# Four fields of 32 samples to a gather, tiles in four chunks, and the last second-layer contraction in column quarters

**Profiler page.** One profiled execution on the slowest core, in us unless ns is written; L12 is line 12 of the kernel. 1 busy time (PEld: TensorE's weight loads), 2 busy tenths in 40 slices (PEclk: granted clock), 3 DMA queues, 4 the chain that ended last, 5 costly groups with the idle time before them and its releaser, 6 DMA issues.

```text
span 174.4 us, 3226 instructions
## 1 busy us (share of the span) xinstructions
PE 161.8 (93%) x1324; PEld 150.0 (86%) x1324; DVE 74.1 (43%) x185; ACT 76.6 (44%) x192; POOL 106.5 (61%) x110
## 2 busy tenths in 40 slices
PE   6699989999789989999998999999899799998995
PEld 6566658998779879989998998999899689998993
DVE  6983652969912406662060295403305870000011
ACT  2067882435454660545546054545613364441021
POOL 4877787778977777777777777777777710000000
PEclk9999999999978999999999999999999999999999
DMA  5991001000001010100001100010011000000000
GB/s 125 347 288 17 11 13 17 13 13 17 4 8 15 15 32 11 15 15 15 11 19 20 24 15 15 11 19 12 15 32 15 11 9 6 0 0 21 0 0 0
DMA packets 6537, 5.44 MB, mean 31 GB/s; under 512 B 3097, under 2 KB 5849, under 8 KB 6394
## 3 DMA queue, kind: packets, MB, share of 16 engines
q1 hardware_dynamic: 3194, 3.52, 6.7%
q0 software_dynamic: 3328, 1.71, 6.5%
HBM read 4.93 MB, written 0.00 MB: 28 GB/s over the span
## 4 chain that ended last, share of the span: by engine, by line
POOL 55%; PE 19%; issue 17%; DVE 3%; DMA 3%; ACT 1%; POOLq 1%
POOL gathered L216 55%; PE bank L243 4%; PE bank L265 3%; PE bank L250 3%; PE bank L233 2%; DMA gathered<-in_tbl,ids_sb 2%; PE bank L295 2%; DVE xy L536 2%; DMA ids_sb<-in_ids 1%; PE bank L271 1%; DVE prodx L527 1%; POOLq L60 1%; PE bank L283 1%; PE bank L279 1%; PE bank L287 1%
## 5 line engine op out<-in xcount | busy, mean ns | idle before, releaser
L216 POOL DMA_INDIRECT gathered<-in_tbl,ids_sb x104 | 105.8, 1017 | 33.0 <-issue 31.4
L243 PE MATMUL bank<-xdiag,prodx 128*127 128x108 f32 x256 | 36.1, 285 | 0.3 <-ACT xdiag L366 0.3
L233 PE MATMUL bank<-ident 128*128 128x128 f32 x242 | 30.6, 289 | 2.1 <-POOL ident L210 1.5
L233 PEld LDWEIGHTS bank<-ident 128*128 128x128 f32 x242 | 29.6, 204 | 3.3 <-POOL ident L210 1.5
L243 PEld LDWEIGHTS bank<-xdiag,prodx 128*127 128x127 f32 x256 | 31.8, 195 | 0.5 <-ACT xdiag L366 0.5
L515 DVE STREAM_TRANSPOSE xp<-gathered 128x288 f32<-128x288 f32 (+2 forms) x16 | 6.5, 408 | 58.9 <-DMA gathered<-in_tbl,ids_sb 58.6
L366 ACT COPY xdiag<-xy 32x288 f32<-32x288 f32 (+2 forms) x64 | 25.0, 391 | 8.7 <-DVE xy L519 8.1
L376 ACT COPY tx<-bank 127x432 f32<-127x432 f32 x32 | 16.6, 518 | 24.4 <-PE bank L243 24.4
L250 PE MATMUL bank<-xdiag,xy 128*99 128x36 f32 x256 | 26.2, 250 | 0.0
L250 PEld LDWEIGHTS bank<-xdiag,xy 128*99 128x99 f32 x256 | 25.5, 169 | 0.0
L265 PE MATMUL bank<-tx,cx 127*128 127x128 f32 x208 | 23.9, 275 | 0.0
(11 more groups left out here) (61 smaller groups left out, 129.0 us busy)
## 6 DMA issues: line engine op xcount, KB each, us to landing
gathered<-in_tbl,ids_sb POOLq DMA_INDIRECT x104, 2.4
tx<-in_L_rec_W SPq DMA_DIRECT2D x1, 1088.0 KB, 7.6
wt<-in_W_top SPq DMA_DIRECT2D x2, 512.0 KB
tx<-in_L_rec_W SPq DMA_DIRECT2D x1, 576.0 KB, 4.0
w1raw<-in_L_rec_W SPq DMA_DIRECT2D x1, 338.0 KB, 3.2
zq<-ty SPq DMA_DIRECT2D x8, 36.0 KB
ids_sb<-in_ids SPq DMA_DIRECT2D x1, 52.0 KB, 2.1
dense_t<-in_dense_ctx SPq DMA_DIRECT2D x1, 32.0 KB, 7.3
```

What stands on the lines that cost most here:

```text
L216: pool.indirect_dma_start(gathered[:, t, f, :], None, tables[f], bass.IndirectOffsetOnAxis(ids_sb[:, t, f:f + 1], axis=0)).then_inc(gather ...
L233: nc.tensor.matmul(bank[b][:, 0:P], ident[:, :], ident[:, :], start=True, stop=True)
L243: mx = nc.tensor.matmul(bank[n % 3][0:XR, i * NX:(i + 1) * NX], px[:, s, :], d[:, s, :], start=True, stop=True)
```

**Starting point.**

| what | before |
|---|---|
| time, median of three | 174.89 us |
| the profiled execution: its time, and the span of its trace | 176.22 us, 174.4 us |
| TensorE matmul busy | 161.8 us (93%) |
| `warm_up` matmuls (L233) among it | 30.6 us |
| VectorE busy | 74.1 us (43%) |
| ScalarE busy | 76.6 us (44%) |
| GpSimd busy | 106.5 us (61%) |
| chain of waits: GpSimd's gathers (L216); TensorE; issue | 55%; 19%; 17% of the span |
| one gather (L216), from issue to landing, median | 2.4 us |
| granted TensorE clock over the span, mean | 0.99 |

**Reference program.**

```python
e = jnp.stack([tbl_0[ids[:, 0]], ..., tbl_25[ids[:, 25]]], axis=1)         # 512 x 26 x 32
def _cin_layer(x_prev, x0, W, b):
    return jnp.einsum('bik,bjk,hij->bhk', x_prev, x0, W) + b[None, :, None]
x1 = _cin_layer(e, e, W1, b1)                                              # 128 rows
x2 = _cin_layer(x1, e, W2, b2)                                             # 128 rows
z = jnp.sum(jnp.concatenate([x1, x2], axis=1), axis=-1)                    # 512 x 256
h = jnp.concatenate([z, dense_ctx], axis=1)                                # 512 x 272
h = jnp.maximum(h @ W_top1 + b_top1, 0.0)                                  # 512 wide
h = jnp.maximum(h @ W_top2 + b_top2, 0.0)                                  # 256 wide
y = h @ W_top3
```

**Change tried.** The 26 tables are one table in memory, and GpSimd adds each field's first row to the ids once. A gather now brings four fields of 32 samples (8 slots of 4 samples); two gathers of a tile bring two fields of 64 samples. There are still 26 gathers of 128 rows in a tile, but six of them, with half of a mixed one, complete a chunk of 32 samples. VectorE, ScalarE and `moments` work chunk by chunk. The first warm-up of 54 matmuls is gone, and those of a tile (14 for 16) stand behind the third chunk of tiles 0 to 2. In the last tile the second layer is split: `cin_head` contracts the first 96 samples behind the third chunk's `moments`; `cin_tail` contracts the last 32 samples with the samples as the 32 stationary columns and the weights moving, in four column quarters of the array in turn, and a matmul with a folded identity adds the four quarters up. The diff, cut to its core:

```diff
-            pool.wait_ge(ids_loaded, 16)
+            pool.wait_ge(ids_loaded, 32)
+            nc.gpsimd.tensor_tensor(rows_sb[:, :, :], ids_sb[:, :, :], at(bases_sb, 0, (0, TILES), (1, F)), ALU.add
+                                    ).then_inc(rows_ready, 1)
+            pool.wait_ge(rows_ready, 1)
+            def gather(t, slot, arrived):
+                pool.indirect_dma_start(gathered[:, t, slot, :], None, table,
+                                        bass.IndirectOffsetOnAxis(rows_sb[:, t, slot:slot + 1], axis=0)
+                                        ).then_inc(arrived, 16)
             for t in range(TILES):
-                for n, (f0, fields, _) in enumerate(PARTS):
-                    for f in range(f0, f0 + fields):
-                        pool.indirect_dma_start(gathered[:, t, f, :], None, tables[f],
-                                                bass.IndirectOffsetOnAxis(ids_sb[:, t, f:f + 1], axis=0)
-                                                ).then_inc(gathered_in[n][t], 16)
+                for b in range(2):
+                    gather(t, b * SLOTS, mixed_in[t][b])
+                    for h in (2 * b, 2 * b + 1):
+                        first = b * SLOTS + 1 + (h % 2) * 6
+                        for i in range(4):
+                            gather(t, first + i, ab_in[t][h])
+                        for i in range(4, 6):
+                            gather(t, first + i, c_in[t][h])
...
+            def layer2(n, cols):
+                if n < F:
+                    return cx[0:XR, n, :], tx[0:XR, n, cols]
+                return cy[0:YR, n - F, :], ty[0:YR, n - F, cols]
+            LAST = TILES - 1
+            HEAD = (CH - 1) * Q
+            def cin_head():
+                pe.wait_ge(tile_out, LAST)
+                pe.wait_ge(x_out, XU * LAST + XU * (CH - 1) // CH)
+                pe.wait_ge(y_out, XU * LAST + XU * (CH - 1) // CH)
+                for n in range(F + NC):
+                    w, m = layer2(n, slice(0, HEAD))
+                    nc.tensor.matmul(bank[Z2][:, 0:HEAD], w, m, start=(n == 0), stop=(n == F + NC - 1))
+            def cin_tail():
+                pe.wait_ge(x_out, XU * TILES)
+                pe.wait_ge(y_out, XU * TILES)
+                z1 = bank[Z1][:, 0:P]
+                nc.tensor.matmul(z1, zwx[0:XR, :], tx[0:XR, F, :], start=True, stop=False)
+                nc.tensor.matmul(z1, zwy[0:YR, :], ty[0:YR, NC, :], start=False, stop=False)
+                for n in range(F + NC):
+                    w, m = layer2(n, slice(HEAD, P))
+                    q = n % 4
+                    last = nc.tensor.matmul(bank[ZT][q * Q:(q + 1) * Q, 0:P], m, w,
+                                            start=(n < 4), stop=(n >= F + NC - 4))
+                last.then_inc(zt_done, 1)
+                pe.wait_ge(packed, 32 * TILES)
+                for b in range(2):
+                    last = nc.tensor.matmul(z1, zwc[0:4 * NAB, b, :], zq[0:4 * NAB, b, :], start=False, stop=(b == 1))
+                last.then_inc(z_done, 1)
+                pe.wait_ge(fold_ready, 1)
+                pe.wait_ge(zt_out, 1)
+                nc.tensor.matmul(bank[Z2][:, HEAD:P], zt[:, :], fold[:, :], start=True, stop=True).then_inc(z_done, 1)
...
-            warm_up(WARM_FIRST)
 
             for t in range(TILES):
-                pe.wait_ge(diag_ready, NP * (t + 1))
-                pe.wait_ge(prod_ready, NP * (t + 1))
-                for n in range(4):
-                    moments(t, n * XU // 4, (n + 1) * XU // 4)
-                    if t == 0:
-                        if n == 1:
-                            pe.wait_ge(orders_added, 4)
-                        if n:
-                            weight_transposes(*LATE_PARTS[n - 1])
-                cin(t)
+                for h in range(CH):
+                    if t == 0 and h == CH - 1:
+                        pe.wait_ge(orders_added, 4)
+                        weight_transposes(EARLY, len(late))
+                    pe.wait_ge(diag_ready, 2 * (CH * t + h) + 2)
+                    pe.wait_ge(prod_ready, CH * t + h + 1)
+                    moments(t, h * XU // CH, (h + 1) * XU // CH)
+                    if h == CH - 2 and t < LAST:
+                        warm_up(WARM_TILE, H2[1])
+                    elif h == CH - 2:
+                        cin_head()
+                if t < LAST:
+                    cin(t)
+                else:
+                    cin_tail()
                 tower(t)
-                if t + 1 < TILES:
-                    warm_up(WARM_TILE, H2[1])
...
-            def diagonal(t, n):
+            def diagonal(t, h, part):
                 d, x = xdiag[t % 2], xy[t % 2]
-                f0, fields, col = PARTS[n]
-                if t < 2 and n == 0:
+                f0, fields, col = ((0, NAB, NC), (NAB, NC, 0))[part]
+                if t < 2 and h == 0 and part == 0:
                     act.wait_ge(consts_ready, t + 1)
-                if t >= 2 and n == 0:
+                if t >= 2 and h == 0 and part == 0:
                     act.wait_ge(y_filled, XU * (t - 1))
-                act.wait_ge(x_transposed, NP * t + n + 1)
+                act.wait_ge(x_transposed, 2 * (CH * t + h) + part + 1)
                 for g in range(G):
-                    last = nc.scalar.copy(d[g * Q:(g + 1) * Q, :, g * J + f0:g * J + f0 + fields],
-                                          x[g * Q:(g + 1) * Q, :, col:col + fields])
+                    last = nc.scalar.copy(d[g * Q:(g + 1) * Q, h * QC:(h + 1) * QC, g * J + f0:g * J + f0 + fields],
+                                          x[g * Q:(g + 1) * Q, h * QC:(h + 1) * QC, col:col + fields])
...
             empty_prep(0, NAB)
-            diagonal(0, 0)
+            diagonal(0, 0, 0)
+            diagonal(0, 0, 1)
             empty_prep(NAB, U1)
             empty_prep(U1, U1 + EARLY)
-            for n in range(1, NP):
-                diagonal(0, n)
+            diagonal(0, 1, 0)
+            diagonal(0, 1, 1)
             for t in range(TILES):
-                for n in range(4):
-                    sums(t, n * XU // 4, (n + 1) * XU // 4)
-                    if t == 0 and n:
-                        empty_prep(U1 + LATE_PARTS[n - 1][0], U1 + LATE_PARTS[n - 1][1])
+                sums(t, 0)
+                diagonal(t, 2, 0)
+                sums(t, 1)
+                diagonal(t, 2, 1)
+                sums(t, 2)
+                if t == 0:
+                    empty_prep(U1 + EARLY, U)
+                diagonal(t, 3, 0)
+                diagonal(t, 3, 1)
+                sums(t, 3)
                 if t + 1 < TILES:
-                    diagonal(t + 1, 0)
+                    diagonal(t + 1, 0, 0)
+                    diagonal(t + 1, 0, 1)
                 if t == 0:
                     act.wait_ge(tower_loaded, 16 * 7)
+                if t == TILES - 1:
+                    act.wait_ge(zt_done, 1)
+                    nc.scalar.copy(zt[:, :], bank[ZT][:, 0:P]).then_inc(zt_out, 1)
                 z_rows(t)
-                if t + 1 < TILES:
-                    diagonal(t + 1, 1)
                 hidden(t)
                 if t + 1 < TILES:
-                    for n in range(2, NP):
-                        diagonal(t + 1, n)
+                    diagonal(t + 1, 1, 0)
+                result(t)
+                if t + 1 < TILES:
+                    diagonal(t + 1, 1, 1)
...
+            def chunk_ab(t, h):
                 x, px = xy[t % 2], prodx[t % 2]
-                f0, fields, col = PARTS[n]
-                dve.wait_ge(x_transposed, NP * t + n + 1)
-                if n < 2:
-                    last = nc.vector.tensor_tensor(at(px, n * TA, (XR, Q), (NA, DIST), (1, NA)),
-                                                   at(x, col, (XYW, Q), (0, DIST), (1, NA)),
-                                                   at(xp, 0, (WRAP, Q), (1, DIST), (1, NA)), ALU.mult)
-                else:
-                    for q in range(col, col + fields):
-                        last = nc.vector.tensor_tensor(at(px, 2 * TA + tri(q), (XR, Q), (1, q + 1)),
-                                                       at(x, 0, (XYW, Q), (1, q + 1)),
-                                                       at(xp, q, (NC, Q), (0, q + 1)), ALU.mult)
-                if n == 1:
-                    last = nc.vector.tensor_tensor(at(x, NC + NAB, (XYW, Q), (NA, NA), (1, NA)),
-                                                   at(x, NC, (XYW, Q), (1, NA), (0, NA)),
-                                                   at(xp, 0, (WRAP, Q), (0, NA), (1, NA)), ALU.mult)
-                last.then_inc(prod_ready, 1)
-            def hidden(t):
+                s0, a, first = h * QC, (h % 2) * XPA, (t * F + h // 2 * SLOTS + 1 + (h % 2) * 6) * E
+                dve.wait_ge(ab_in[t][h], 16 * 4)
+                nc.vector.transpose(at(xp, a, (WRAP, 2), (1, NA - 1), (XPW, QC)), at(gathered, first, (E, 4), (1, E)))
```

(207 more changed lines are left out.)

**Outcome.** The edit cost 7.0% of the run time.

The changed kernel takes 187.5 us where the kernel before takes 175.0: 1.070 times as long, with an interval of 1.064 to 1.077. Some of its executions took 204.6 us, and the profile is of one of those: by its mean clock of 0.84 it has some 65 us at the lower clock level (an estimate, 2 x 0.16 x 202.8), where the 0.926 of the executions of 187.5 us gives 27.5 us, so that its last stretch at that level, 34 us, is about the difference, and the 187.5 us are what has to be explained.

What follows compares the result with a forecast made beforehand. Gathers were taken to bound the kernel. From TensorE free at 149 us, moments 3.2, eviction 1, first layer 0.5, tail 2.5 to 5, fold 1.2 and 7.7 gave 165 to 167.5 us span, plus half: 166.5 us expected (162.5 to 171.5).

Steps and rivals of the forecast that it cites:

- The strongest way to the other side: First or last tile: idle waits between chunks halve TensorE's clock, about 20 us of work doubles, about 186 us; slower 0.04.
- The gathers set the start of the last tile: Last tile: gathers, ending at 140.3 us and hardly moving, set its start; what is left after the last gather changes.
- A tile costs TensorE about 31 us against 32.4 us of gathers: Tiles after the first: TensorE's work per tile stays just below the time of the gathers, with little slack left.
- The first tile ends some 8 us earlier: First tile: half of the weight sums, which kept TensorE until 48.4 us, now run between chunks, ending it 8 us earlier.
- The head, 34 matmuls like the 26 that took 5.97 us, takes about 6.5 us: Last tile, behind chunk three's moments and evictions: contraction of the first 96 samples, about 6.5 us, TensorE free at 149.
- The tail takes 2.5 to 5 us: Last tile, after the first layer: contraction of the last 32 samples, 2.5 to 5 us, less if the quarters overlap.

**Why the prediction was wrong.**

The main cause of the outcome is TensorE's granted clock. The change cuts TensorE's work in chunks and removes the 54 identity matmuls ahead of the first tile, and TensorE then waits 1.4 to 3.1 us for ScalarE's copies between chunks. Behind such waits the profile has the clock at its lower level, 1.2 GHz, for about 10 us at a time, twice in the first tile and once in tile 1, with the engine busy nearly all of it. With 38 identity matmuls put into these waits, and nothing else changed, the clock was 1.00 throughout and the time fell from 187.5 to 174.8 us, the time of the kernel before. With only the waits of 1.4 us taken away, by ScalarE's order of work and without a filler, the clock stayed at 1.00 from tile 1 to the end. The Trainium skill, "TensorE: Matmul & The Clock Gate", Part 1, says that the throttled state is the default and that activity releases it. The traces agree, as far as every stretch at the lower level begins behind a wait.

Point by point:

- *The strongest way to the other side: waits between chunks leave TensorE idle, and its clock falls.* This is what happened, with a forecast chance of 0.04 for slower. The way was named, in the first tile or the last, but the sum held no term for it: that is the step that failed. Its 186 us came near the 187.5 measured in part by luck: it doubled 20 us of work, where the clock cost 12.7 us, and left out the 6.7 us that the waits themselves cost. The trace of before gave a warning: behind a wait of 1.7 us in the first tile the kernel before has a granted clock of 0.54 for 3 us (50 to 53 us). The chance should have followed from the number of waits that the change makes, and the removed fillers should have had a price.
- *The gathers set the start of the last tile, so the work behind the last gather is what counts.* This step failed too. It held for the kernel before only just: the last gather landed at about 141.8, ScalarE's last copy was done at 144.34, and TensorE, still in its filler, began the last tile at 144.76. After the change the gathers, whose end had not moved (140.0 us), left the chain. VectorE waited 58.6 us for gathers and 27.0 us for TensorE before; in the changed kernel with the waits filled, at full clock, it waited 11.2 us for gathers and 66.0 us for TensorE. In the kernel of 168.05 us, without fallen clock and without these waits, the last chunk was ready at 144.9 us and TensorE came at 150.3.
- *A tile costs TensorE about 31 us against 32.4 us of gathers.* Mis-sized: at full clock a tile of the changed kernel took 33.3 us (119.38 to 152.69), against 31.35 before. The 2 us are in the main a wait of 1.42 us, because ScalarE copied eight of the third chunk's 26 fields only after the evictions of the second, and one of 0.64 us, because VectorE put a chunk's products between the two hidden layers. With both orders changed, and the first tile's waits filled, the tile took 30.9 us, as forecast, and the kernel 168.05 us.
- *The first tile ends some 8 us earlier, for the weight sums run between the chunks.* 5.3 us earlier at full clock (71.5 for 76.8 us, in the kernel with the filled waits); 4.4 us later in the profile of the changed kernel (81.2 us), since two of the falls lie there.
- *The head, 34 matmuls like the 26 that took 5.97 us, takes about 6.5 us.* By those rows 34 of them are 7.8 us; the sum took off 1.3 us and gave no reason (the head has 96 moving columns for 128). It took 7.8 us at full clock: 52 records with 96 moving columns in 6.02 us, where 52 with 128 took 5.97. Fewer moving columns saved nothing.
- *The tail takes 2.5 to 5 us.* 34 matmuls in the four quarters took 2.2 us at full clock, better than the forecast, against 7.7 us for the same contraction of a whole tile. The Trainium skill, "TensorEngine Tiling (Array Packing)", Overview, gives up to four times the speed where a dimension of the matmul, here the stationary columns, is at most 32. The trace agrees, with 7.7 / 2.2 = 3.5, though a part of that may be the weight loads, whose records are also shorter (110 ns for 192); no run has 32 stationary columns without the quarters. But the head comes on top of the tail: with TensorE the limit, the kernel with the split took 168.05 us and without it 167.10.

So the forecast 166.5 us was nearly reached, with 168.05 us, by a kernel whose chunks don't make TensorE wait and whose first tile is filled; that it lies so close is in part luck, since TensorE's own work sets it and not the gathers. The kernel as it was changed lost 6.7 us to its orders of work and 12.7 us to the clock.

What stays open: in the one trace of the changed kernel that was kept, an execution of 204.6 us, three waits of the same 1.42 us, in tiles 1, 2 and 3, were followed by a fall of the clock in tile 1 and in the last, and by none in tile 2. Length alone doesn't decide it either: behind a wait of 1.73 us the clock fell in the kernel before, and behind another of 1.73 us, in the building of the weights of the kernel of 168.05 us, it did not. No run here shows what decides it. The 27.5 us at the lower level in the executions of 187.5 us are less than the first three falls of that trace together (30.7 us); where they had them, no trace shows. Nor was a kernel tried in which the 54 identity matmuls are back.

**What to carry to other kernels.**

Before a stage is cut in pieces so that it can start earlier, count the waits that the pieces put on TensorE, and give each the price of the work behind it at half clock; a filler inside a wait that is there anyway costs nothing (behind 5 identity matmuls in the wait of 1.42 us, the next matmul came as late as without them). Then ask whether the engine that is to start earlier has the time: here TensorE was busy for 93% of the span, so that earlier data had nobody to take them. A part of that, 30.6 us, was identity matmuls, and no run here shows how many of them a tile needs. And a copy that TensorE waits for belongs ahead of the evictions that only follow TensorE.

**What was not expected of the hardware.**

- Waits of 1.4 us were enough, in two of three places, to be followed by a fall to 1.2 GHz, and in tile 1 the clock was still there from 89.5 to 99.0 us, while TensorE was busy without a break (9.5 us of 9.5).
- A float32 matmul of 96 moving columns takes as long as one of 128, when each has new weights of 128 columns: 6.02 and 5.97 us for 26 of them.
- 34 float32 matmuls with 32 stationary and 128 moving columns, sent in turn to four column quarters, take 2.2 us, some 64 ns each, where 34 with 128 stationary columns take 7.7 us, 226 ns each. The records don't show it: one lasts 272 ns in the quarters and 275 ns without them.
